# A decoder layer on one core: where the residual sums, one tile's statistics and one weight tile's low part are computed around attention's projections

**Profiler page.** One profiled execution on the slowest core, in us unless ns is written; L12 is line 12 of the kernel. 1 busy time (PEld: TensorE's weight loads), 2 busy tenths in 40 slices (PEclk: granted clock), 3 DMA queues, 4 the chain that ended last, 5 costly groups with the idle time before them and its releaser, 6 DMA issues. The chain is left out here.

```text
span 3199.6 us, 43111 instructions
## 1 busy us (share of the span) xinstructions
PE 3113.7 (97%) x17176; PEld 2708.0 (85%) x17176; DVE 1914.9 (60%) x3022; ACT 974.0 (30%) x1718; POOL 431.5 (13%) x253
## 2 busy tenths in 40 slices
PE   7999999999999999999997999999999999999998
PEld 7998789988799978999876888878888888888887
DVE  5236574568855678634764875797667875531111
ACT  3322223322243322322111552255415552111110
POOL 2332121110321102211021000100001000100000
PEclk9999999999999999999998999999999999999999
DMA  7766557655476555677645667776696767755552
GB/s 282 287 248 251 203 183 287 256 218 198 162 276 259 217 210 185 222 279 301 223 143 215 249 230 293 299 263 233 238 348 230 266 243 284 284 212 190 202 193 105
DMA packets 222135, 757.47 MB, mean 237 GB/s; under 512 B 17648, under 2 KB 116208, under 8 KB 170352
## 3 DMA queue, kind: packets, MB, share of 16 engines
q1 hardware_dynamic: 143184, 682.34, 57.6%
q10 hardware_dynamic: 73120, 55.58, 5.2%
q0 software_dynamic: 5632, 16.80, 1.4%
HBM read 578.48 MB, written 188.76 MB: 240 GB/s over the span
## 5 line engine op out<-in xcount | busy, mean ns | idle before, releaser
L59 PE MATMUL att_ps<-att_w,att_act_hi 128*128 128x256 f32 x2048 | 585.7, 286 | 0.0
L60 PE MATMUL att_ps<-att_w,att_act_hi 128*128 128x256 f32 x2048 | 580.8, 284 | 0.0
L61 PE MATMUL att_ps<-att_w,att_act_lo 128*128 128x256 f32 x2048 | 580.4, 283 | 0.0
L59 PE MATMUL att_ps<-att_act_hi,att_w 128*128 128x512 f32 x1024 | 408.8, 399 | 23.9 <-DVE att_x_tok L506 10.0
L59 PE MATMUL mix_o_ps<-mix_down_w,mix_h_hi 128*128 128x512 f32 x1024 | 402.8, 393 | 5.2 <-issue 4.6
L59 PE MATMUL mix_hy_ps<-mix_xT_hi,mix_up_w 128*128 128x512 f32 x1024 | 403.0, 394 | 2.5 <-DVE mix_xT_lo L1712 2.5
L61 PE MATMUL att_ps<-att_act_hi,att_w 128*128 128x512 f32 x1024 | 403.9, 394 | 0.0
L60 PE MATMUL att_ps<-att_act_lo,att_w 128*128 128x512 f32 x1024 | 402.6, 393 | 0.0
L61 PE MATMUL mix_hy_ps<-mix_xT_hi,mix_up_w 128*128 128x512 f32 x1024 | 400.3, 391 | 0.0
L60 PE MATMUL mix_hy_ps<-mix_xT_lo,mix_up_w 128*128 128x512 f32 x1024 | 399.8, 390 | 0.0
L61 PE MATMUL mix_o_ps<-mix_down_w,mix_h_lo 128*128 128x512 f32 x1024 | 399.4, 390 | 0.0
(11 more groups left out here) (213 smaller groups left out, 4946.1 us busy)
## 6 DMA issues: line engine op xcount, KB each, us to landing
mix_up_w<-w_split SPq DMA_DIRECT2D x128, 1024.0 KB, 5.3
mix_down_w<-w_split SPq DMA_DIRECT2D x64, 2048.0 KB, 7.9
att_w<-w_att SPq DMA_DIRECT2D x52, 2048.0 KB, 8.2
w_split<-attk_stage_pair SPq DMA_DIRECT2D x64, 1024.0 KB, 5.0
attk_stage_raw<-w_ffn SPq DMA_DIRECT2D x64, 512.0 KB, 8.8
w_att<-att_w SPq DMA_DIRECT2D x12, 2048.0 KB, 12.1
att_x_tok<-x SPq DMA_DIRECT2D x36, 512.0 KB, 4.8
both_x<-w_kvqp SPq DMA_DIRECT2D x16, 1024.0 KB, 8.4
```

Of the source, the lines that this page charges most:

```text
L59: pe.matmul(out, w_hi, x_hi, start=start, stop=False)
L60: pe.matmul(out, w_hi, x_lo, start=False, stop=False)
L61: return pe.matmul(out, w_lo, x_hi, start=False, stop=stop)
```

**Starting point.**

| | before |
|---|---|
| time, median of 3 runs | 3199.52 us (3197.34 to 3202.16) |
| the profiled execution's own time | 3201.41 us |
| its span | 3199.6 us |
| PE busy | 3113.7 us (97%) |
| DVE busy | 1914.9 us (60%) |
| ACT busy | 974.0 us (30%) |
| POOL busy | 431.5 us (13%) |
| granted TensorE clock, mean | 0.991 |

**Reference program.**

```python
def _L0_attn_ref(x, w_qkv, w_proj, b_proj):
    ...
    qkv = (x @ w_qkv.T).reshape(B, N, 3, C)
    q, k, v = (qkv[:, :, 0], qkv[:, :, 1], qkv[:, :, 2])
    ...
    q = jax.nn.relu(to_heads(q))
    k = jax.nn.relu(to_heads(k))
    v = to_heads(v)
    v_pad = jnp.pad(v, ((0, 0), (0, 0), (0, 1), (0, 0)), constant_values=PAD_VAL)
    vk = jnp.einsum('bhen,bhdn->bhed', v_pad, k)
    out = jnp.einsum('bhed,bhdn->bhen', vk, q)
    out = out[:, :, :-1] / (out[:, :, -1:] + EPS)
    out = out.reshape(B, C, N).transpose(0, 2, 1)
    return out @ w_proj.T + b_proj
...
x = x + _L0_attn_ref(_layernorm(x, axis=-1), L0_attn_w_qkv, L0_attn_w_proj, L0_attn_b_proj)
x = x + _L0_xattn_ref(4, 1024, 1024, L0_xattn_w, L0_xattn_u, _layernorm(x, axis=-1), ctx_2048)
x = x + _L0_ffn_ref(_layernorm(x, axis=-1), L0_ffn_w_r, L0_ffn_b_r, L0_ffn_w1, L0_ffn_b1, L0_ffn_w2, L0_ffn_b2)
```

**Modification.**

- `add_x1` is split: the sum stays in it, the statistics of the sum move to `stats_x1`. In the projections VectorE now does `add_x1`, `low_o`, `stats_x1` where it did `low_o`, `add_x1` with statistics. For tile 7, `stats_x1` comes behind `low_xt` and `norm_a` in the next batch's first step.
- For the second to fourth batch, the statistics of x tile 3 (`stats_a`, and its `deviation_a` on GpSimd) move from the first step of keys and values to i = 15 of the projection before.
- In the first batch, the low part of the fourth projection weight tile (`low_wp(3)`) moves from GpSimd to VectorE, behind `attend(b, 15)`; the store of the third tile waits for one more count, since the two may end in either order.

```diff
--- before.py
+++ after.py
@@ -240,7 +240,7 @@
                 sp.dma_start(w_att[i * P:(i + 1) * P, :], w[:, i % 2].rearrange("p h n -> p (h n)").bitcast(F32)).then_inc(w_stored[i % 2], 16)
 
             def store_wp(j):
-                sp.wait_ge(w_lo_ready, 12 + j + 1)
+                sp.wait_ge(w_lo_ready, 12 + j + 1 + (j == 2))
                 for part, a in enumerate((act_hi, act_lo)):
                     sp.dma_start(w_att[(12 + j) * P:(13 + j) * P, part * 2048:(part + 1) * 2048].rearrange("p (k n) -> p k n", k=KT),
                                  wp_view(a, j).bitcast(F32)).then_inc(wp_stored, 16)
@@ -504,6 +504,9 @@
                 dve.wait_ge(proj_done, b * 16 + t // 2 * 4 + 3 + s)
                 dve.wait_ge(xb_ready, n + 1)
                 dve.tensor_tensor(x_tok[:, s, :], ps[:, s * 4:s * 4 + 2, :].rearrange("p a n -> p (a n)"), x_tok[:, s, :], ALU.add).then_inc(x1_ready, 1)
+
+            def stats_x1(b, t):
+                n, s = b * 8 + t, t % 2
                 dve.wait_ge(x1_ready, n + 1)
                 for h in range(2):
                     dve.bn_stats(b_stats[:, h, :], x_tok[:, s, h * HALF:(h + 1) * HALF]).then_inc(b_step, 1)
@@ -674,10 +677,12 @@
                             stats_a(b, t + 3)
                         if g == 0 and t + 1 < TT:
                             low_xt(b, t + 1)
-                        if g == 0 and t == 0:
+                        if b == 0 and g == 0 and t == 0:
                             stats_a(b, 3)
                         if g == 0 and t <= 4:
                             norm_a(b, t + 3)
+                        if b and g == 0 and t == 0:
+                            stats_x1(b - 1, 7)
                         if g and t == 2:
                             head_blocks(b, g - 1)
                         if g and t == 3:
@@ -700,14 +705,19 @@
                         low_o(b, u - 14)
                     side(q_tick(b, u))
                 attend(b, 15)
+                if b == 0:
+                    dve.wait_ge(w_hi_ready, 16)
+                    dve.tensor_tensor(wp_view(act_lo, 3), w_raw[:, 1, :].rearrange("p (k n) -> p k n", k=KT),
+                                      wp_view(act_hi, 3).bitcast(F32), ALU.subtract).then_inc(w_lo_ready, 1)
                 for i in range(16):
                     if i == 15 and b + 1 < B:
                         low_xt(b + 1, 0)
                     if i >= 3 and i % 4 in (3, 0):
                         done = (i - 3) // 4 * 2 + (1 if i % 4 == 0 else 0)
+                        add_x1(b, done)
                         if done + 2 < TT:
                             low_o(b, done + 2)
-                        add_x1(b, done)
+                        stats_x1(b, done)
                         if i % 4 == 3:
                             norm_x1(b, done)
                     if i >= 4 and i % 4 == 1:
@@ -717,9 +727,12 @@
                             stats_a(b + 1, i // 2 - 4)
                         if i in (9, 11, 13):
                             norm_a(b + 1, i // 2 - 4)
+                        if i == 15:
+                            stats_a(b + 1, 3)
                     for tick in p_ticks(b, i):
                         side(tick)
             add_x1(B - 1, 7)
+            stats_x1(B - 1, 7)
             norm_x1(B - 1, 7)
 
         @block.gpsimd
@@ -781,7 +794,7 @@
                     for t in range(TT):
                         if b and g == 0 and t == 0:
                             deviation_x1(b - 1, 7)
-                        if g == 0 and t <= 4:
+                        if g == 0 and (1 if b else 0) <= t <= 4:
                             deviation_a(b, t + 3)
                         if b == 0 and g and t == 3:
                             low_w(g + 1)
@@ -802,12 +815,13 @@
                     side(q_tick(b, u))
                 if b == 0:
                     low_wp(2)
-                    low_wp(3)
                 for i in range(16):
                     if i >= 3 and i % 4 in (3, 0):
                         deviation_x1(b, (i - 3) // 4 * 2 + (1 if i % 4 == 0 else 0))
                     if 4 <= i < 16 and i % 4 in (2, 3):
                         add_bias(b, i // 4 * 2 + i % 4 - 2)
+                    if b + 1 < B and i == 15:
+                        deviation_a(b + 1, 3)
                     if b + 1 < B and i in (8, 10, 12):
                         deviation_a(b + 1, i // 2 - 4)
                     for tick in p_ticks(b, i):
```

**Estimate beforehand.** TensorE, busy 97% of the span, was taken to bound the kernel. Savings of 2.1 + 4.5 + 2 = 8.6 us took 3199.5 to 3191 us, range 3184 to 3197.

**After the run.** New time over old: 0.9969, so close to no change.

| | before | after |
|---|---|---|
| time, median | 3199.76 us (3197.34 to 3202.16, 6 runs) | 3188.9 us (3187.63 to 3194.47, 6 runs) |
| ratio after to before | | 0.9969, 95% interval 0.9957 to 0.9982 |
| span of the profiled execution | 3199.6 us | 3187.2 us |
| DVE busy | 1914.9 us | 1927.9 us |
| POOL busy | 431.5 us | 424.0 us |

The kernel is faster by 10.9 us in the medians. By the ratio it is 0.31%, or 9.9 us, and the interval runs from 5.8 to 13.8 us.

The account below looks back on a forecast made before the run.

Parts of the forecast that it names:

- The weight tile: At the first batch's projections: one low part moves to VectorE, engines taking turns, so TensorE's 6.2 us wait shrinks by 2.1 us.
- The projections: Residual sum placed ahead of the low part: five TensorE waits shortened by 0.5 to 1.1 us, saving 4.5 us.
- the one on the third batch: Third batch's projections: VectorE goes from step to step without idle time, so the new order gives nothing.
- The joints: Between batches, GpSimd's 0.66 us deviation wait goes and the 2.32 us transpose wait shrinks equally; three joints save 2 us.

**Why the prediction was right, and which of its steps were not.**

The main cause: VectorE now adds the residual while ScalarE still makes the high part that the next low part needs, so TensorE waits less for VectorE in the second and third batch's projections (2.3 and 1.4 us less), and behind the third batch's wait a stretch at 1.2 GHz goes too (1.7 us). That order alone, without the other parts, measured 4.6 us of the 10.9 (3194.41 us against 3199.04), or 0.16% of 0.31% by the ratios. Moving the weight tile alone measured 1.9 us, the joints alone 0.7 us; by the ratios these are 0.08% and 0.09%, and neither is clear of noise by its time. The forecast of 8.6 us came near in part by luck: it left out the clock, which gave time back, and counted on 8.6 us less of waiting, where all of TensorE's listed waits fell by 4.7 us.

**The weight tile: right.** The low part of one weight tile moved from GpSimd to VectorE. The prediction had the two engines take turns and so gave 2.1 us, not the 4.5 us of two engines at once. TensorE's wait fell from 6.21 to 3.91 us, 2.3 us. VectorE's operation took 4.59 us beside GpSimd (which ended at 348.50 + 4.58 = 353.08 us, 2.15 us before VectorE's end at 355.23), and 2.28 us with GpSimd idle. The Trainium skill (SBUF — State Buffer, SBUF: two separate sides) says that a VectorE operation with two SBUF inputs and a GpSimd one that reads SBUF exclude each other for the whole instruction; the trace agrees, since 353.08 plus 2.28 is 355.36, within 0.2 us of where VectorE ended.

**The projections: the size right by luck.** Here VectorE now adds the projection to x ahead of the low part. The prediction gave 4.5 us, by five waits shortened by 0.5 to 1.1 us; with the new order alone 4.6 us were measured. But in that kernel's trace TensorE's waits for VectorE's sum or low part fell from 10.0 to 7.3 us, by 2.7 us and not 4.5; the 1.7 us of clock in the third batch, told of below, would make up most of the rest. The second batch behaved as said: its waits for VectorE fell from 3.6 to 1.3 us. The step that failed is the one on the third batch, "Where VectorE goes from step to step without idle time, as in the third batch, the order gives nothing". Its wait fell from 2.46 to 1.11 us. VectorE had no idle time just ahead of that wait, but it had some 38 us earlier, where it stood idle for ScalarE's high part. There the sum went in, and VectorE kept the lead. ScalarE's copy and VectorE's two steps, first with the old order put back in the third batch, then in the kernel after:

```profile
1227.63 1.06 ACT L899 ACTIVATE att_w<-att_o 128x1024 fp32r<-128x1024 f32 x1 [4.67 <-PE att_ps L61]
1228.72 1.23 DVE L500 TENSOR_TENSOR att_w<-att_o,att_w 128x1024 fp32r<-128x1024 f32 x1 [3.71 <-ACT att_w L899]
1229.87 1.22 DVE L506 TENSOR_TENSOR att_x_tok<-att_ps,att_x_tok 128x1024 f32<-128x1024 f32 x1
```

```profile
1228.38 1.06 ACT L897 ACTIVATE att_w<-att_o 128x1024 fp32r<-128x1024 f32 x1 [6.09 <-PE att_ps L61]
1228.30 1.23 DVE L506 TENSOR_TENSOR att_x_tok<-att_ps,att_x_tok 128x1024 f32<-128x1024 f32 x1 [3.97 <-PE att_ps L61]
1229.47 1.23 DVE L500 TENSOR_TENSOR att_w<-att_o,att_w 128x1024 fp32r<-128x1024 f32 x1
```

Counted from the start of ScalarE's copy, the second of VectorE's steps ends 3.46 us on with the old order and 2.32 us on with the new one, 1.14 us earlier. The fourth batch gave nothing, though the prediction counted on it: 4.0 us of waits before, 5.3 us after, and 5.3 and 5.5 us in two other kernels with the old order. There, 4.9 of the 5.3 us come behind a step of VectorE that waits for rows gathered by DMA, whatever the order of sum and low part; in the kernel before the same step had been idle for 8.68 us, in the kernel after for 8.43 us:

```profile
1654.91 2.48 DVE L633 BATCH_NORM_STATS2 att_g_stats<-both_x 128x6 f32<-128x512 f32 x4 [8.43 <-DMA both_x<-out,both_mine]
```

**The clock: left out of the prediction.** In the third batch's projections the 2.46 us wait was followed by a stretch at 1.2 GHz, which shows as a granted clock of 0.83 over 10 us and costs 1.7 us; behind the 1.11 us wait it is gone. With only the third batch put back to the old order, wait and stretch both returned, and TensorE lost 2.9 us there. The 1.36 us that the wait grew by thus cost about twice its own length. The Trainium skill (TensorE: Matmul & The Clock Gate, What's actually happening) has TensorE's clock set by how busy it has lately been; the trace agrees, with 1.00 behind 1.11 us of idle time and 0.83 around 2.47 us. Over the whole profiled span the listed waits are 4.7 us shorter, and the clock accounts for an estimated 7.6 us more of the 12.4. Not all of that is the change's doing, as said below.

**The joints: the mechanism incomplete, the size not settled.** Between two batches, statistics of VectorE were moved. The prediction gave 2 us, 0.66 us at each joint. With the joints' change alone the medians say 0.7 us and the ratio 2.9 us, with 0 to 5.8 us as its interval, so the time can't tell the two sizes apart. The prediction was right that VectorE is full there and that the first long wait of a transpose shrinks, at the first joint by 0.76 us (2.32 to 1.56). The step that failed there was to count that as saved. Two transposes later the statistics of x tile 6 waited for their load, 1.59 us instead of 0.65, and the transpose behind them 1.43 us instead of 0.48. The load was issued 3.5 us earlier (450.43 against 453.97 us) and its data was there only 2.6 us earlier (455.86 against 458.46 us), so a DMA and not VectorE's order set that point. In all five traces with the new joints that later wait is 1.43 to 1.80 us. The traces of the joints alone and of the kernel before differ by 1.4 us over all three joints.

**What stays open.** In the kernel before, a wait of 3.88 us for a weight load near 1606 us was followed by a stretch at half clock; after, it was 2.89 us with no such stretch (granted clock from 1590 to 1620 us: 0.89 and 1.00). Over the other six kernels that wait was between 2.30 and 3.35 us and the clock there 0.89 to 1.00, without a line to one part of the change. Between 1290 and 1310 us the clock was 0.91 before and 1.00 after, but 0.91 in all six others, the one with all but the weight tile among them. The difference of the two profiled spans (12.4 us) holds both; the part of the change's 10.9 us that comes from them isn't settled. Nor is it settled what the joints save through the clock: behind the 2.32 us wait at the first joint it fell in two of three traces (0.93 from 445 to 470 us), behind 1.56 or 1.57 us in none of five.

**What to carry to other kernels.**

Where an engine waits for another's output ahead of two independent steps, put the step that needs nothing first: here 1.2 us of addition went into the time of ScalarE's copy, and it was the one part of the change whose gain stood clear of noise by itself. Idle time to fill may lie far ahead of the wait that it shortens, 38 us here. Before counting a shortened wait as saved, follow the same chain two or three steps on, to the next load or to the next engine that has its own schedule. And a tile moved from GpSimd to VectorE so that both work at once gained only the difference of their times for the tile here (4.5 and 2.3 us), as the two took turns.

**What the runs showed of the hardware.**

- VectorE's subtraction of 128x2048 elements from SBUF took 2.28 us with GpSimd idle and 4.59 us when GpSimd's own of the same form was under way as it began.
- A wait of 2.46 or 2.47 us of TensorE in the third batch's projections came with a stretch at 1.2 GHz in four of four traces, one of 1.11 or 1.12 us at the same place in none of four.
- A wait of 3.8 to 3.9 us at the first projection was followed by a granted clock of 0.94 in two traces and of 0.89 in two others (345 to 375 us); one of 6.21 us by 0.89 in all four. What a wait costs in clock is thus not a fixed sum. Near 1595 us two waits of 2.88 and 2.89 us were followed by 1.00.
